# Head norm by centred weights and squares, and a spread-out routing order, in a two-layer graph kernel

## What was changed

Keys and values come from weights from which each head's mean column has been subtracted once, so the means of heads are zero and the variance is the mean of squares: ScalarE squares both banks, VectorE reduces the squares and forms one scale per head, the inverse root of the product of the two variances, which goes onto the values alone; keys are only copied. The inverse root takes 12 steps for 14. In the last gather stage heads go two tiles to an edge tile, so MIXED is 13; sums of edges alternate between two PSUM banks; PE sums a tile's edges first and then does what waits for VectorE; VectorE does a group's next step at the beginning of the following edge tile and builds the one-hots of the next tile before it takes this tile's sum. Groups are of 5, 5, 5, 5, 3 and 2 tiles, and begin two or three edge tiles apart. Waits that held ranks back until places were marked are gone or moved. The diff is cut to its core.

```diff
+        kv_sq = aux[0:ROWS, 2048:2048 + 2 * INNER]
...
             ch(e.tensor_scalar(ai, vi, 1, None, ALU.logical_shift_right))
+            ch.add(e.tensor_scalar(b, v, -0.5, None, ALU.mult))
             ch(e.tensor_scalar(yi, ai, -1.0, float(0x5F3759DF), ALU.mult, ALU.add))
             for _ in range(3):
                 ch(e.tensor_tensor(a, y, y, ALU.mult))
-                ch(e.tensor_tensor(b, a, v, ALU.mult))
-                ch(e.tensor_scalar(b, b, -0.5, 1.5, ALU.mult, ALU.add))
-                ch(e.tensor_tensor(y, y, b, ALU.mult))
-
-        RSQ = 14
-
-        def head_norm_stats(e, ch, kb, vb):
-
-            for h in range(HEADS):
-                ch.add(e.bn_stats(hstat[:, h, :], kb[0:ROWS, h * DH:(h + 1) * DH]))
-            for h in range(HEADS):
-                ch.add(e.bn_stats(hstat[:, HEADS + h, :], vb[0:ROWS, h * DH:(h + 1) * DH]))
-            ch.wait()
+                ch(e.tensor_tensor(a, a, b, ALU.mult))
+                ch(e.scalar_tensor_tensor(y, a, 1.5, y, ALU.add, ALU.mult))
+
+        RSQ = 12
+
+        def center_heads(e, ch, weights, sums):
+
+            w = weights.rearrange("p k (h d) -> p (k h) d", d=DH)
+            ch(e.tensor_reduce(sums, w, AX.X, ALU.add))
+            ch(e.tensor_scalar(sums, sums, 1.0 / DH, None, ALU.mult))
+            ch(e.tensor_tensor(w, w, sums.unsqueeze(2).broadcast_to([128, 4 * HEADS, DH]), ALU.subtract))
+
+        def square_heads(e, kb, vb, kn, vn):
+
+            e.activation(kn, kb[0:ROWS, :], ACT.Square)
+            return e.activation(vn, vb[0:ROWS, :], ACT.Square)
+
+        def head_scale(e, ch, squares, squares_read):
+
+            v, pair, y, a, b = hsm[:, 0, :], hsm[:, 1, 0:HEADS], hsm[:, 3, 0:HEADS], hsm[:, 4, 0:HEADS], hsm[:, 5, 0:HEADS]
+            ch(e.tensor_reduce(v, squares.rearrange("p (h d) -> p h d", d=DH), AX.X, ALU.add))
+            e.sem_inc(squares_read, 1)
+            ch(e.tensor_scalar(v, v, 1.0 / DH, EPS, ALU.mult, ALU.add))
+            ch(e.tensor_tensor(pair, v[:, 0:HEADS], v[:, HEADS:], ALU.mult))
+            rsqrt(e, ch, y, pair, a, b)
+
+        HSQ = 3 + RSQ
+
+        def scale_values(e, vbank, vn):
+            return e.tensor_tensor(vn.rearrange("p (h d) -> p h d", d=DH), vbank[0:ROWS, :].rearrange("p (h d) -> p h d", d=DH),
+                                   hsm[:, 3, 0:HEADS].unsqueeze(2).broadcast_to([ROWS, HEADS, DH]), ALU.mult)
...
-        def first_onehots(e, g, t, ch):
+        def first_onehots(e, g, t, ch, own_order=False):
 
             n, before, first = tile_rounds(e, t)
+            if own_order:
+                e.wait_ge(g.hot_ready, e.snap(nc.s_assert_within(before, 1, TILES * MAX_ROUNDS,
+                          skip_runtime_bounds_check_because="a round before the tile") * PARTS))
...
         def sum_edges(e, g, t, ps):
 
             n, before, first = tile_rounds(e, t)
-            e.wait_ge(g.seg_read, t + 1)
+            if g.banks == 1:
+                e.wait_ge(g.seg_read, t + 1)
+            elif t >= g.banks - 1:
+                e.wait_ge(g.seg_read, t + 2 - g.banks)
...
-                def normalise_k(t):
-                    e.wait_ge(s_hns, t + 1)
+                def square(t):
+                    e.wait_ge(s_kv, t + 2)
                     e.wait_ge(s_dots, t + 1)
-                    k_norm_act(e, bank[1], kn).then_inc(s_kn, 1)
+                    square_heads(e, bank[1], bank[2], kn, vn).then_inc(s_sq, 1)
+
+                def keep_k(t):
+                    e.wait_ge(s_sqr, t + 1)
+                    e.activation(kn, bank[1][0:ROWS, :], ACT.Copy).then_inc(s_kn, 1)
...
                 copy_rows(0)
-                normalise_k(0)
+                square(0)
+                keep_k(0)
                 with e.Fori(0, TILES - 1) as t:
                     copy_rows(e.snap(t + 1))
+                    square(e.snap(t + 1))
                     copy_groups(t)
-                    normalise_k(e.snap(t + 1))
+                    keep_k(e.snap(t + 1))
...
-                    e.wait_ge(s_kv, t + 2)
-                    head_norm_stats(e, ch, bank[1], bank[2])
-                    e.wait_ge(s_kn, t + 1)
-                    head_norm_scale(e, ch)
-                    e.sem_inc(s_hns, 1)
-
-                def normalise_v(t, ch):
-                    e.wait_ge(s_dots, t + 1)
-                    v_norm_dve(e, ch, bank[2], vn).then_inc(s_vn, 1)
+                    e.wait_ge(s_sq, t + 1)
+                    head_scale(e, ch, kv_sq, s_sqr)
+
+                def normalise_v(t):
+                    scale_values(e, bank[2], vn).then_inc(s_vn, 1)
...
+                e.wait_ge(s_wkv_in, 16)
+                center_heads(e, ch, wkv, hsm_sum[:, :])
+                e.sem_inc(s_wkvc, 1)
...
-        g3 = Gather("rows", 2, row_table, DIM)
+        g3 = Gather("rows", 2, row_table, DIM, 2)
...
-        heads_of, s = [], 0
-        for t in range(TILES):
-            heads_of.append(list(range(s, min(s + 2 - t % 2, TILES))))
-            s += len(heads_of[t])
+        heads_of = [list(range(2 * t, min(2 * t + 2, TILES))) for t in range(TILES)]
         MIXED = next(t for t in range(TILES) if not heads_of[t])
-        attention_at = {MIXED: 0, MIXED + 1: 1, MIXED + 2: 2, MIXED + 4: 3}
-        turn_at = {t + 1: i for t, i in attention_at.items()}
-        rank_at = {t + 2: i for t, i in attention_at.items()}
-        place_at = {t + 3: i for t, i in attention_at.items()}
+        SIZES = (5, 5, 5, 5, 3, 2)
+        routed = [list(range(sum(SIZES[:i]), sum(SIZES[:i + 1]))) for i in range(len(SIZES))]
+        attention_at = {MIXED: 0, MIXED + 2: 1, MIXED + 4: 2, MIXED + 7: 3, MIXED + 10: 4}
+        turn_at = {t + 1: i for t, i in attention_at.items() if t + 1 < TILES}
+        rank_at = {t + 2: i for t, i in attention_at.items() if t + 2 < TILES}
+        place_at = {t + 3: i for t, i in attention_at.items() if t + 3 < TILES}
+        ENDING = range(4, len(SIZES))
+        edge_ps = (bank[0], bank[3])
...
-                def normalise_k(h):
-                    e.wait_ge(s_ehns, h + 1)
-                    if h >= 2:
-                        e.wait_ge(s_edots, h - 1)
-                    k_norm_act(e, kvb[h % 2][0], kvn[h % 2][0]).then_inc(s_ekn, 1)
+                def normalise_heads(heads):
+                    for h in heads:
+                        if h >= 2:
+                            e.wait_ge(s_edots, h - 1)
+                        e.wait_ge(s_ekv, h + 1)
+                        square_heads(e, *kvb[h % 2], *kvn[h % 2]).then_inc(s_esq, 1)
+                        e.wait_ge(s_esqr, h + 1)
+                        e.activation(kvn[h % 2][0], kvb[h % 2][0][0:ROWS, :], ACT.Copy).then_inc(s_ekn, 1)
...
-                def gnn_rows(t):
+                def turn_sums(t):
                     e.wait_ge(s_agg, t + 1)
-                    for k in range(KB):
-                        mm = e.transpose(bank[3][:, k * ROWS:(k + 1) * ROWS], agg[:, k * 128:(k + 1) * 128],
-                                         ident[0:ROWS, 0:ROWS])
-                    mm.then_inc(s_aggtp, 1)
-                    e.wait_ge(s_aggT, t + 1)
                     if t:
                         e.wait_ge(s_gnnr, t)
                     for k in range(KB):
-                        e.matmul(bank[4][0:ROWS, 0:DIM], aggT[:, k, :], gnn_w[:, k, :], start=(k == 0), stop=False)
-                    e.matmul(bank[4][0:ROWS, 0:DIM], ones[0:1, 0:ROWS], rowb[0:1, 1, :], start=False, stop=True)\
-                        .then_inc(s_gnn, 1)
+                        mm = e.transpose(bank[4][:, k * ROWS:(k + 1) * ROWS], agg[t % 2][:, k * 128:(k + 1) * 128],
+                                         ident[0:ROWS, 0:ROWS])
+                    mm.then_inc(s_aggtp, 1)
+
+                def gnn_rows(t):
+                    e.wait_ge(s_aggT, t + 1)
+                    ps = bank[4][0:ROWS, DIM:2 * DIM]
+                    for k in range(KB):
+                        e.matmul(ps, aggT[:, k, :], gnn_w[:, k, :], start=(k == 0), stop=False)
+                    e.matmul(ps, ones[0:1, 0:ROWS], rowb[0:1, 1, :], start=False, stop=True).then_inc(s_gnn, 1)
...
                 def ranks(i):
 
                     e.wait_ge(s_route, i + 1)
-                    if i:
-                        e.wait_ge(s_placed, i)
...
+                e.wait_ge(s_ewkvc, 1)
                 for t in range(TILES):
-                    for h in heads_of[t]:
+                    sum_edges(e, g3, t, edge_ps[t % 2])
+                    heads = heads_of[t]
+                    if t:
+                        turn_sums(t - 1)
+                        for h in heads_of[t - 1]:
+                            add_dots(h)
+                    for h in heads[:1]:
                         keys_and_values(h)
                     if t:
                         gnn_rows(t - 1)
+                    for h in heads[1:]:
+                        keys_and_values(h)
                     if t == MIXED:
```

(210 more changed lines are left out.)

83 lines of the change are left out of this document (26 added, 57 removed).

## The program it belongs to

```python
def instance_norm(t):                      # over the 64 elements of a head
    mu = mean(t, -1); var = mean((t - mu) ** 2, -1)
    return (t - mu) * rsqrt(var + 1e-5)

def mix(x, w_qkv, w_out, b_out):           # both layers: 8 heads of 64
    q, k, v = split(x @ w_qkv.T)
    k, v = instance_norm(k), instance_norm(v)
    dots = einsum("hnd,hne->hde", k, v)
    return (einsum("hnd,hde->hne", q, dots) / N) @ w_out.T + b_out

xn = layernorm(x)
x = x + relational_gnn(xn) + mix(xn, ...)             # layer 0: two relational steps
x = x + ffn_on_the_chosen_half(layernorm(x))
xn = layernorm(x)
x = x + relu(mean_over_edges(xn) @ W.T + b) + mix(xn, ...)   # layer 1
xf = layernorm(x)
top, idx = top_k(xf @ Wg + bg + bias, 2)
x = x + sum(softmax(top) * expert[idx](xf))           # 8 experts, 256 -> 512 -> 256
```

## The kernel as it stood

| | before |
|---|---|
| time, median of 3 | 2524.58 us (2524.36 to 2537.66) |
| the profiled execution | 2533.07 us, span 2530.9 us |
| PE busy | 2031.2 us (80%) |
| PE weight loads | 1469.0 us (58%) |
| DVE busy | 1159.0 us (46%) |
| ACT busy | 443.6 us (18%) |
| POOL busy | 1377.8 us (54%) |
| mean granted TensorE clock | 0.899 |

### One profiled run, no edit

How to read it: one execution, slowest core, us unless ns; L and a number is a source line. 1 busy time by engine, 2 the same in 40 slices (tenths; PEclk the granted TensorE clock), 3 DMA queues, 4 the chain that set the end, 5 groups by cost and what they waited for, 6 DMA issues and landing times. The chain is left out here.

```text
span 2530.9 us, 38617 instructions
## 1 busy us (share of the span) xinstructions
PE 2031.2 (80%) x8882; PEld 1469.0 (58%) x8883; DVE 1159.0 (46%) x4101; ACT 443.6 (18%) x1135; POOL 1377.8 (54%) x1442
## 2 busy tenths in 40 slices
PE   1699878898898958989898954888888688959992
PEld 0344356666666636767676732555555456749991
DVE  2622246666656614434444447566664333432223
ACT  0211111111111101212222202121120000003330
POOL 0000077777777647777777604777777425404552
PEclk9799989999999979999999966898999657859996
DMA  8647434444444433333333333333333212312226
GB/s 173 185 141 228 155 115 143 144 144 135 148 145 146 139 115 100 103 102 102 102 102 99 95 108 103 102 102 101 100 102 100 72 44 85 109 43 64 70 69 180
DMA packets 110032, 291.87 MB, mean 115 GB/s; under 512 B 26856, under 2 KB 49690, under 8 KB 101135
## 3 DMA queue, kind: packets, MB, share of 16 engines
q0 software_dynamic: 65376, 178.61, 24.1%
q1 hardware_dynamic: 31364, 72.63, 9.8%
q10 hardware_dynamic: 13205, 39.65, 5.3%
HBM read 218.24 MB, written 72.55 MB: 115 GB/s over the span
## 5 line engine op out<-in xcount | busy, mean ns | idle before, releaser
L308 POOL DMA_INDIRECT whole<-rel_table,row_idx x832 | 827.9, 995 | 311.1 <-issue 246.0
L376 PE MATMUL bank<-whole 128*125 x2700 | 666.9, 406 | 118.2 <-SPq L316 90.1
L376 PEld LDWEIGHTS bank<-whole 128*125 128x125 f32 x2700 | 529.9, 201 | 243.5 <-issue 152.7
L308 POOL DMA_INDIRECT whole<-row_table,row_idx x416 | 414.1, 996 | 232.4 <-issue 120.5
L334 DVE TENSOR_TENSOR whole<-iota_t,dst_of 128x750 f32<-128x750 f32 x225 | 198.2, 937 | 35.2 <-DVE iota_t L341 26.8
L657 PE MATMUL bank<-whole,xts 128*125 128x512 f32 x400 | 176.0, 593 | 1.4 <-POOL xts L540 1.4
L929 PE MATMUL bank<-split 128*125 128x512 f32 (+1 forms) x750 | 171.5, 386 | 1.0 <-DVE split L979 1.0
L929 PEld LDWEIGHTS bank<-split 128*125 128x125 f32 x750 | 133.8, 187 | 40.1 <-issue 11.6
L1478 POOL DMA_INDIRECT side<-row,aux x58 | 56.1, 967 | 168.8 <-PE bank L1665 96.7
L540 POOL COPY xts<-xnt 128x250 f32 x25 | 9.7, 395 | 252.9 <-PE bank L657 154.2
L823 ACT ACTIVATE aux<-bank,hsm 125x64 f32<-125x64 f32 x304 | 94.2, 415 | 231.0 <-DVEq L953 141.0
(11 more groups left out here) (319 smaller groups left out, 2500.5 us busy)
## 6 DMA issues: line engine op xcount, KB each, us to landing
rel_table<-hst SPq DMA_DIRECT2D x25, 896.0 KB
rel_table<-hst ACTq DMA_DIRECT2D x25, 896.0 KB
whole<-in_L_gnn_bases SPq DMA_DIRECT2D x16, 960.0 KB, 12.6
whole<-rel_table,row_idx POOLq DMA_INDIRECT x832
whole<-in_L_ffn_W SPq DMA_DIRECT2D x16, 512.0 KB, 8.6
whole<-row_table,row_idx POOLq DMA_INDIRECT x416
whole<-done ACTq DMA_DIRECT2D x5, 1120.0 KB
rel_w<-whole SPq DMA_DIRECT2D x64, 64.0 KB, 1.7
```

The lines of the kernel that those rows point to most:

```text
L308: e.indirect_dma_start(ring[:, c % SLOTS, 0:DIM], None, g.table, bass.IndirectOffsetOnAxis(ap=row_idx[:, c:c + 1].bitcast(U32), axis=0))\
L376: mm = e.matmul(ps[0:ROWS, 0:g.width], hots[h][:, j, :], ring[:, ds(slot, 1), 0:g.width].rearrange("p a d -> p (a d)"), start=False, stop= ...
```

## Measured

Change in run time: -3.5%.

The changed kernel takes 2440.38 us (median; 2439.88 to 2441.58), against 2529.28 us for the kernel before over its four runs then (the 2524.58 us from which the forecast starts is the median of the first three); the ratio is 0.9646 with an interval of 0.9614 to 0.9678. The forecast was 2412 us, 2388 to 2448.

What follows compares the result with a forecast made beforehand. The prediction took GpSimd's gathers, stalled in the last stage when PE frees no ring slots, as the bound: 2524.6 - 90 (gathers) - 24 (end) + 2 (first layer) = about 2412 us, range 2388 to 2448.

Steps and rivals of the forecast that it cites:

- The forecast's mechanism: Last gather stage, routed tiles: PE sits behind VectorE inside each edge tile, frees no slots; GpSimd waits 102.2 us.
- The strongest objection named beforehand: Last gather stage: two heads' tiles per edge tile overrun gathers' 22 us by 11; about 2540 us; chance slower 0.03.
- The term for the gathers: Last gather stage: most of GpSimd's 102.2 us wait for PE goes, so the gathers end about 90 us earlier.
- this allowance: Last gather stage: 12 us left for overruns in tiles with two routing steps and where the attention matrix is mixed.
- The term for the end: Last landed rows to first expert: 69 us shrink to some 45 with a last group of two tiles, 24 us less.
- The term for the first layer: First layer's gather stage: no gain from the shorter head norm; centring the weights adds 2 us at its start.

## Review

### Why the prediction was right in its direction, and high in two of its terms

**The main cause.** The kernel got faster because GpSimd's gathers are stopped less in the last gather stage: there GpSimd waited 106.4 us for TensorE to free ring slots before and 44.1 us after, and the stretch from its first to its last gather went from 639.9 to 576.6 us. This is 63.3 of the 92.8 us by which the span fell. What did it is the order, not the shorter norm: with the new head norm alone the kernel took 2512.2 us and that wait was still 104.5 us. The forecast's mechanism was right: before, TensorE waited 39.6 us in four places of the routed tiles for VectorE's copy of its last sum (37.1 us with the norm alone), and after the change no such wait is left there. The mean granted clock of the routed stretch rose too, from 0.68 (1958 to 2202 us) to 0.81 (1840 to 2122 us); what part of the gain that is was not taken apart. With the new order but routing only from edge tile 17, in denser groups, the kernel took 2459.4 us, with routing from tile 13 2440.4 us. How much of the rest belongs to summing first, to VectorE's work one tile later and to the second PSUM bank was not taken apart either.

**The norm is what makes the early start affordable.** The strongest objection named beforehand was that two tiles of heads in one edge tile would overrun the gathers. It did not come true: the gathers kept 50 in 63.2 us there, at a clock of 1.00. With the old norm put back in the second layer it did: that kernel took 2480.4 us, its gathers 37 us more, and TensorE's dots waited 38.8 us in ten places for ScalarE's scaled keys. So the same norm that by itself shortens that stage by 6 us is worth 40 us once the order depends on it; the parts don't add up.

**The term for the gathers was too large: 90 us forecast, 63.3 us measured.** The forecast took the 102.2 us that GpSimd had waited in the routed stretch and left 12 us of it for routed tiles that overrun; 44.1 us of wait remained. The step that failed is this allowance: it named the low clock of before (0.59), but put no routed tile at the clock that it would have. In two routed tiles with one group TensorE is busy 53.76 of 57.95 us, so it is work that fills them, but at a mean clock of 0.74. This stretch in windows of 4 us (busy by PE, PEld, DVE, ACT, POOL, then PEclk) shows the level falling as the gates end (at 1890.0 us), rising in the sums (at 1896.8 us), and falling again among the small products of the ranks (at 1907.1 us), with hardly any idle time there:

```profile
1888.00:1892.00 4.00, 1.96 (x14) 1.78 (x14) 0.00 (x0) 0.00 (x0) 3.09 (x4) 0.75 0.53 160
1892.00:1896.00 4.00, 2.96 (x7) 2.23 (x8) 2.97 (x15) 0.00 (x0) 2.83 (x4) 0.50 0.62 197
1896.00:1900.00 4.00, 4.00 (x18) 3.38 (x18) 1.32 (x3) 0.00 (x0) 2.83 (x3) 0.90 0.33 98
1900.00:1904.00 4.00, 3.77 (x18) 2.73 (x16) 1.63 (x2) 0.19 (x1) 3.08 (x3) 1.00 0.34 100
1904.00:1908.00 4.00, 3.76 (x21) 3.04 (x22) 1.07 (x3) 0.19 (x1) 3.05 (x4) 0.88 0.34 98
1908.00:1912.00 4.00, 4.00 (x12) 2.73 (x12) 2.29 (x12) 0.00 (x0) 3.09 (x4) 0.50 0.32 100
1912.00:1916.00 4.00, 4.00 (x9) 2.19 (x9) 4.00 (x11) 0.00 (x0) 3.09 (x4) 0.50 0.34 101
```

TensorE's pieces there (start, us, what, idle time before and what ended it) show the price: the sums behind the gates take 9.65 us and those behind the attention 10.97 us, where a tile at the full clock takes 8.04 us.

```profile
1892.76 0.46 PE L381 MATMUL bank<-zeros 1*125 1x256 bf16 x1 [2.81 <-issue]
1893.51 9.65 PE L393 MATMUL bank<-whole 128*125 x36 [0.28 <-issue]
...
1907.03 2.21 PE L1634 MATMUL bank<-aux,ones 125*125 125x8 f32 x10
...
1925.00 10.97 PE L393 MATMUL bank<-whole 128*125 x36
...
2058.57 8.04 PE L393 MATMUL bank<-whole 128*125 x36
```

The attention of a group took 15.7 us behind the ranks (1909.1 to 1924.8) and 8.4 us where it followed larger products (2050.2 to 2058.5). By these pieces the lower clock costs the two tiles 7.3 us in the attention and 1.6 and 2.9 us in the sums, 11.8 us as an estimate. At 50 gathers in 63.2 us the gathers of two tiles need 42 us, so that these two overrun them by 16 us. With unused products between the gates and ranks the mean clock was 0.93, each attention product fell from 631 to 379 ns (the 0.50 and 1.00 levels, 1.2 and 2.4 GHz), and two routed tiles took 51.38 us, 11.4 us of them for the added products. But GpSimd's wait fell only to 36.1 us, and the kernel took 2434.5 us, which is not clear of noise. So what the clock costs these tiles is shown; how much of the 44.1 us it accounts for stays open. The Trainium skill, page "TensorE: Matmul & The Clock Gate", section "HAM oscillation — how this bites in real kernels", tells of a clock that falls in the waits for data between batches of products. The trace does not show that order here: behind the gates of three groups the level fell within 0.3 us of the start of an idle stretch of some 2.8 us (at 1890.0 us 0.05 us after the last gate product), once (at 2074.3 us) while the gates still ran, and among the ranks with TensorE idle for under 0.5 us at a time.

**The term for the end was too large: 24 us forecast, 13.9 us measured.** The forecast had the 69 us between the last landing and the first expert shrink to 45; they shrank to 55.8 (2122.3 to 2178.1 us, 13.5 us less by these marks). The small last group does what was said: with a last group of five the kernel took 2456.9 us, and 74.6 us passed there. The step that failed is that the group of three, of which the ranks were named, and the steps that hardly shrink with a group were given too little time; the forecast does not say how its 24 us are made up. The transposes and gates of the group of three stand on TensorE from 2128.4 to 2132.1 us, ahead of the last group's attention, which then runs at the lower clock (four products in 2.07 us for 1.13): from the last landing to the last group's first sum on VectorE 20.4 us pass, where it was 18.2 before, with three tiles more. The ranks and places of the group of three stand on VectorE from 2148.3 to 2153.2 us, but mostly beside TensorE's transposes and gates for the last group, which end at 2152.7 us, and so cost little. From the first sum of the last group to its places it is 19.3 us (2142.7 to 2162.0) instead of 31.5; VectorE's short operations take nearly as long for two tiles as for five (the 14 of the choice 2.7 us for 3.1).

```profile
2162.01 3.14 PE L1643 MATMUL bank<-side 125*128 125x208 f32 x8 [4.13 <-DVEq L1823]
```

**The term for the first layer had the wrong sign: +2 us forecast, -16.0 us measured.** The step that failed was that TensorE's 33.4 us of wait for summed rows had nothing to do with the head norm. It looked like the plain delay of the operations behind a sum, but for 20 of these us VectorE was late: its first operation behind the sum had waited for TensorE in only 7 of 22 tiles; in 15 the profile puts its idle time (60.3 us) down to the engine's own instruction stream, behind the norm and the copies. In one of these tiles the sum was done at 839.8 us, VectorE's last operation of the norm ended at 837.0, and it came to the sum at 841.0. After the change VectorE stands ready in all 22 tiles and TensorE waits 13.0 us. With the old norm put back in the first layer alone the wait was 30.9 us and the kernel took 2454.5 us, 14 us more. Centring the weights put off TensorE's first keys by 9.3 us (326.3 for 317.1 us), of which 1.2 us were left by its sums at 344.3 us (343.1 us before).

**What of the range was luck.** The two terms that were too large (27 and 10 us) and the one that was too pessimistic (18 us) cancel in part and leave 19 us. Another 8.5 us come from the start of the sum: 2524.6 us, while its rows are of an execution of 2533.1 us. That the time still fell into the range, near its upper end, is in part luck: it took the 16 us of the first layer, which the forecast had ruled out. With the old norm put back in that layer the kernel took 2454.5 us, above the upper bound of 2448.

### What to carry to other kernels

Where a ring of transfers sets the pace, look whether the engine that frees its slots waits inside a step for what its own last product triggers. Here it paid to let it sum first and the other engine work one step behind, as parts of one new order. When a wait looks like the bare delay of a dependent operation, see what that operation itself was waiting for: if not for its input, then its engine was late, and shortening anything ahead of it there counts. Size a stretch of mixed small and large products by rows at the clock that it will have, and not by the same products in a dense stretch.

### What the runs showed of the hardware that was not expected

TensorE's clock fell to 0.50 while the engine was nearly always busy: at 1907.1 us among 20 product instructions of 8 to 40 columns (1905.9 to 1909.2 us), and at 2074.3 us among gate products of 8 columns. With eight instructions of 256 columns among the ranks, and 22 more among and behind the gates, the mean was 0.93 over two tiles, so that more work took less time (51.38 us for 57.95 us). Even so it fell once there among the gates (at 1938.7 us).
